# Edge layers of a graph network in units of eight groups, with one scan for the running sums

## The diff under test

The work goes in 98 units of eight groups, written out in full on every engine. VectorE's addition covers 1024 columns (two banks of PSUM and eight slots) and writes its result in PSUM in the order feature, then group. Relu and weight are one instruction on it, in place. The running sums of the eight groups are one scan over 1024 columns: its factor is `same` (as bf16, spread over the features by ScalarE), with 0 at the first group of each unit, so that the scan starts anew for each feature; what comes over from the unit before is added to the first group by a small instruction ahead. ScalarE then copies the sums back to the order of `run_tab`. It no longer copies the edge attributes ahead of the transpose. The ring has two halves of eight slots in place of four quarters.

```diff
@@ in gine_prep and ahead of it
         run = area(o + 3 * J, RUN * D)
+        inner = area(38000, J)
...
-                        link(nc.vector.memset(run, 0.0))
...
                         link(nc.vector.memset(same_nat[:, 0:1], 0.0))
+                        link(nc.vector.tensor_copy(inner, same_nat))
+                        link(nc.vector.memset(inner[:, ::8], 0.0))
...
-QUADS = J // 4
+UNIT = 8
+UNITS = J // UNIT
 
 def gine_edges():
 
     with ExitStack() as ph:
-        s0, s1, s2, s3 = dma_sems("slot0", "slot1", "slot2", "slot3")
+        s0, s1 = dma_sems("slot0", "slot1")
         out0, out1 = dma_sems("run_out0", "run_out1")
-        staged, tr_done, copied, mm_done, z_done, m_done, run_done = fresh(
-            ph, "staged", "tr_done", "copied", "mm_done", "z_done", "m_done", "run_done")
-        slot_in, run_out = (s0, s1, s2, s3), (out0, out1)
-        stage = [ring[:, RUN * D + k * P:RUN * D + (k + 1) * P] for k in range(2)]
-        ea_T = [ring[:, RUN * D + (2 + k) * P:RUN * D + (3 + k) * P] for k in range(2)]
+        tr_done, copied, spread, mm_done, z_done, m_done, carried, run_done, row_done = fresh(
+            ph, "tr_done", "copied", "spread", "mm_done", "z_done", "m_done", "carried", "run_done", "row_done")
+        slot_in, run_out = (s0, s1), (out0, out1)
+        ea_T = [ring[:, RUN * D + k * P:RUN * D + (k + 1) * P] for k in range(2)]
+        sums_ft = [area(40048 + k * UNIT * D, UNIT * D) for k in range(2)]
+        inner_x = [area(40048 + (4 + k) * UNIT * D // 2, UNIT * D // 2).bitcast(BF) for k in range(2)]
         with nc.Block() as block:
             @block.gpsimd
             def _(pool):
-                for q in range(QUADS):
-                    if q >= 4:
-                        pool.wait_ge(z_done, q - 3)
-                    for k in range(4):
-                        slot = 4 * (q % 4) + k
+                for j in range(UNITS):
+                    later(pool, z_done, j - 1)
+                    for k in range(UNIT):
+                        slot = UNIT * (j % 2) + k
                         nc.gpsimd.indirect_dma_start(
                             out=ring[:, slot * D:(slot + 1) * D], out_offset=None, in_=h_tab,
-                            in_offset=bass.IndirectOffsetOnAxis(ap=src_nat[:, 4 * q + k:4 * q + k + 1], axis=0)).then_inc(slot_in[q % 4], 16)
+                            in_offset=bass.IndirectOffsetOnAxis(ap=src_nat[:, UNIT * j + k:UNIT * j + k + 1], axis=0)).then_inc(slot_in[j % 2], 16)
 
             @block.sync
             def _(sp):
-                with nc.sync.Fori(0, J // RUN) as i:
-                    for h in range(2):
-                        sp.wait_ge(run_done, RUN * i + 8 * h + 8)
-                        sp.dma_start(run_rows[:, bass.ds((RUN * i + 8 * h) * D, 8 * D)], run[:, 8 * h * D:8 * (h + 1) * D]).then_inc(run_out[h], 16)
+                for j in range(UNITS):
+                    sp.wait_ge(row_done, j + 1)
+                    sp.dma_start(run_rows[:, UNIT * j * D:UNIT * (j + 1) * D], run[:, j % 2 * UNIT * D:(j % 2 + 1) * UNIT * D]).then_inc(run_out[j % 2], 16)
                 for h in range(2):
-                    sp.wait_ge(run_out[h], 16 * J // RUN)
+                    sp.wait_ge(run_out[h], 16 * UNITS // 2)
 
             @block.scalar
             def _(act):
-                def sixteen(i):
-                    for u in range(2):
-                        later(act, tr_done, 2 * i + u - 1)
-                        nc.scalar.copy(stage[u], ea_nat[:, bass.ds((2 * i + u) * P, P)]).then_inc(staged, 1)
-                        act.wait_ge(tr_done, 2 * i + u + 1)
-                        later(act, mm_done, 4 * i + 2 * u - 2)
-                        nc.scalar.copy(ea_T[u], bank[6 + u][:, 0:P]).then_inc(copied, 1)
-                sixteen(0)
-                with nc.scalar.Fori(1, J // RUN) as i:
-                    sixteen(i)
+                def rows(j):
+                    act.wait_ge(run_done, j + 1)
+                    later(act, run_out[j % 2], 16 * (j // 2))
+                    nc.scalar.copy(run[:, j % 2 * UNIT * D:(j % 2 + 1) * UNIT * D].rearrange("p (t f) -> p t f", f=D), sums_ft[j % 2].rearrange("p (f t) -> p t f", t=UNIT)).then_inc(row_done, 1)
+
+                for j in range(UNITS):
+                    act.wait_ge(tr_done, j + 1)
+                    later(act, mm_done, j - 1)
+                    nc.scalar.copy(ea_T[j % 2], bank[6 + j % 2][:, 0:P]).then_inc(copied, 1)
+                    later(act, run_done, j - 1)
+                    nc.scalar.copy(inner_x[j % 2].rearrange("p (f t) -> p f t", t=UNIT), inner[:, UNIT * j:UNIT * (j + 1)].unsqueeze(1).to_broadcast([P, D, UNIT])).then_inc(spread, 1)
+                    if j > 1:
+                        rows(j - 2)
+                rows(UNITS - 2)
+                rows(UNITS - 1)
 
             @block.tensor
             def _(pe):
-                def sixteen(i):
-                    for u in range(2):
-                        pe.wait_ge(staged, 2 * i + u + 1)
-                        later(pe, copied, 2 * i + u - 1)
-                        nc.tensor.transpose(bank[6 + u][:, 0:P], stage[u], ident[:, :]).then_inc(tr_done, 1)
-                        pe.wait_ge(copied, 2 * i + u + 1)
-                        later(pe, z_done, 4 * i + 2 * u - 2)
-                        for k in range(2):
-                            nc.tensor.matmul(bank[2 * u + k][:, :], ea_T[u], w_blocks[:, k * 512:(k + 1) * 512], start=True, stop=True).then_inc(mm_done, 1)
-                sixteen(0)
-                with nc.tensor.Fori(1, J // RUN) as i:
-                    sixteen(i)
+                def turn(j):
+                    later(pe, copied, j - 1)
+                    nc.tensor.transpose(bank[6 + j % 2][:, 0:P], ea_nat[:, j * P:(j + 1) * P], ident[:, :]).then_inc(tr_done, 1)
+                turn(0)
+                for j in range(UNITS):
+                    if j + 1 < UNITS:
+                        turn(j + 1)
+                    pe.wait_ge(copied, j + 1)
+                    later(pe, z_done, j)
+                    for k in range(2):
+                        ins_ = nc.tensor.matmul(bank[k][:, :], ea_T[j % 2], w_blocks[:, k * 512:(k + 1) * 512], start=True, stop=True)
+                    ins_.then_inc(mm_done, 1)
 
             @block.vector
             def _(dve):
-                def z_of(k):
-                    return prod[:, k % 2 * 512:(k % 2 + 1) * 512]
-
-                def m_of(k):
-                    return pv[:, k % 2 * 512:(k % 2 + 1) * 512]
-
-                def runs(i, u, k):
-
-                    t = 16 * i + 4 * u + k
-                    slot = 4 * u + k
-                    dve.wait_ge(m_done, t + 1)
-                    later(dve, run_done, t)
-                    if k == 0 and u % 2 == 0:
-                        later(dve, run_out[u // 2], 16 * i)
-                    nc.vector.scalar_tensor_tensor(run[:, slot * D:(slot + 1) * D], run[:, (slot - 1) % RUN * D:((slot - 1) % RUN + 1) * D],
-                                                   same_nat[:, bass.ds(t, 1)], m_of(u)[:, k * D:(k + 1) * D], ALU.mult, ALU.add).then_inc(run_done, 1)
-
-                def step(i, u, behind):
-                    q = 4 * i + u
-                    dve.wait_ge(slot_in[u], 64 * (i + 1))
-                    dve.wait_ge(mm_done, q + 1)
-                    nc.vector.tensor_tensor(z_of(u), bank[u][:, :], ring[:, u * 512:(u + 1) * 512], ALU.add).then_inc(z_done, 1)
-                    for k in range(4):
-                        if behind:
-                            runs(i if u > 0 else i - 1, (u - 1) % 4, k)
-                        dve.wait_ge(z_done, q + 1)
-                        nc.vector.tensor_scalar(m_of(u)[:, k * D:(k + 1) * D], z_of(u)[:, k * D:(k + 1) * D], 0.0,
-                                                weight_nat[:, bass.ds(16 * i + 4 * u + k, 1)], ALU.max, ALU.mult).then_inc(m_done, 1)
-                for u in range(4):
-                    step(0, u, u > 0)
-                with nc.vector.Fori(1, J // RUN) as i:
-                    for u in range(4):
-                        step(i, u, True)
-                for k in range(4):
-                    runs(J // RUN - 1, 3, k)
+                msg = [psum[:, (1 + k) * UNIT * D:(2 + k) * UNIT * D] for k in range(2)]
+                by_feature = lambda t: t.rearrange("p (f t) -> p f t", t=UNIT)
+
+                def carry_in(j):
+                    dve.wait_ge(m_done, j + 1)
+                    if j > 0:
+                        dve.wait_ge(run_done, j)
+                        nc.vector.scalar_tensor_tensor(msg[j % 2][:, ::UNIT], sums_ft[(j - 1) % 2][:, UNIT - 1::UNIT], same_nat[:, UNIT * j:UNIT * j + 1],
+                                                       msg[j % 2][:, ::UNIT], ALU.mult, ALU.add).then_inc(carried, 1)
+
+                def sums(j):
+                    later(dve, carried, j)
+                    dve.wait_ge(spread, j + 1)
+                    later(dve, row_done, j - 1)
```

(16 more changed lines are left out.)

## What the kernel has to compute

```python
# part of a network of four graph layers on 3125 nodes and 100000 edges, 128 features;
# the change touches the edge half of this one (L = 3)
h = x @ W_enc + b_enc
ea = edge_attr @ W_ee + b_ee              # (100000, 16) @ (16, 128)
for i in range(L):
    m = relu(h[src] + ea) * edge_atten
    aggr = segment_sum(m, dst, num_segments=n)
    z = (1.0 + eps[i]) * h + aggr
    z = relu(batch_norm(z @ W1[i] + b1[i]))
    z = z @ W2[i] + b2[i]
    h = relu(z)
```

## The kernel as it stood

| what | before |
|---|---|
| time, median of 3 | 6588.83 us (6584.07 to 6598.26) |
| profiled execution: time, span | 6588.08 us, 6586.4 us |
| busy over the span: PE, DVE, ACT, POOL | 3348.3, 4190.0, 782.7, 4160.8 us |
| stretch 3500 to 3900 us (in an edge layer), busy: PE, DVE, ACT, POOL | 155.45, 222.90, 19.95, 303.38 us |
| same stretch: granted TensorE clock, DMA share | 0.59, 0.32 |
| gather of line 1232: least, median, longest | 938, 944, 1082 ns |
| running sum of one group, line 1289 (DVE), mean | 351 ns |
| first gather of the first edge layer, end of the last one of that layer | 2975.5 us, 3963.46 us |

### Profiler output for the unedited kernel

The page is one execution under the profiler, slowest core; times in us unless marked ns, Lnnn a source line. Parts: engine busy times, 40 slices in busy tenths (PEclk is TensorE's granted clock), DMA queues, the critical chain, the costliest instruction groups (busy, mean ns, idle before and its releaser), DMA issues. The chain is left out here.

```text
span 6586.4 us, 68765 instructions
## 1 busy us (share of the span) xinstructions
PE 3348.3 (51%) x13796; PEld 2062.4 (31%) x13796; DVE 4190.0 (64%) x9506; ACT 782.7 (12%) x2777; POOL 4160.8 (63%) x4239
## 2 busy tenths in 40 slices
PE   3477777746777776553333333433333333333363
PEld 2355555535655555231111111111111111111221
DVE  5577777766777777554555554555554555555597
ACT  0122222201222221000000001000001000000121
POOL 0477777736777775207777776777776777776220
PEclk7677777776777777775655666666556655565586
DMA  0476666627666664543333332333332333333241
GB/s 21 143 204 197 199 196 199 186 78 201 196 195 199 200 195 113 220 128 102 103 103 106 103 103 84 103 106 104 103 106 81 106 103 103 106 103 100 112 159 60
DMA packets 539777, 877.81 MB, mean 133 GB/s; under 512 B 85125, under 2 KB 382577, under 8 KB 531358
## 3 DMA queue, kind: packets, MB, share of 16 engines
q0 software_dynamic: 167968, 479.61, 23.6%
q1 hardware_dynamic: 371576, 395.35, 19.1%
HBM read 553.95 MB, written 320.67 MB: 133 GB/s over the span
## 5 line engine op out<-in xcount | busy, mean ns | idle before, releaser
L1232 POOL DMA_INDIRECT big<-h_tab,big x2352 | 2245.3, 955 | 808.1 <-issue 808.1
L1268 PE MATMUL psum<-big 128*128 128x512 f32 x1176 | 1089.0, 1081 | 1782.5 <-DVE big L1296 1780.4
L635 POOL DMA_INDIRECT big<-kv_tab,big x1664 | 1642.9, 987 | 535.4 <-issue 498.9
L1296 DVE TENSOR_TENSOR big<-psum,big 128x512 f32<-128x512 f32 x588 | 406.7, 692 | 1335.7 <-DMA big<-h_tab,big 1326.0
L1268 PEld LDWEIGHTS psum<-big 128*128 128x128 f32 x1176 | 344.6, 323 | 2360.3 <-issue 1336.9
L764 PE MATMUL psum<-big 128*128 128x136 f32 x3328 | 714.0, 367 | 489.3 <-DVE big L822 308.4
L1289 DVE SCALAR_TENSOR_TENSOR big<-big 128x128 f32<-128x128 f32 x2352 | 825.8, 351 | 23.4
L764 PEld LDWEIGHTS psum<-big 128*128 128x128 f32 x3328 | 612.9, 259 | 586.0 <-issue 558.5
L1301 DVE TENSOR_SCALAR big<-big 128x128 f32<-128x128 f32 x2352 | 705.6, 300 | 0.6 <-issue 0.3
L712 PE MATMUL psum<-big 128*128 x4992 | 587.9, 266 | 107.5 <-DVE big L793 107.2
L720 PE MATMUL psum<-big 128*128 128x128 bf16 x1408 | 568.2, 404 | 96.2 <-ACT big L674 46.5
(11 more groups left out here) (385 smaller groups left out, 3000.8 us busy)
## 6 DMA issues: line engine op xcount, KB each, us to landing
run_tab<-big SPq DMA_DIRECT2D x294, 512.0 KB, 2.8
snap_tab<-big SPq DMA_DIRECT2D x176, 448.0 KB
item_tab<-big SPq DMA_DIRECT2D x208, 272.0 KB
big<-loc_tab SPq DMA_DIRECT2D x104, 512.0 KB, 4.5
big<-h_tab,big POOLq DMA_INDIRECT x2352, 2.5
big<-kv_tab,big POOLq DMA_INDIRECT x1664, 3.6
snap_tab<-big SPq DMA_DIRECT2D x176, 52.0 KB
kv_tab<-big SPq DMA_DIRECT2D x10, 640.0 KB, 2.9
```

What stands on the lines that cost most here:

```text
L635: nc.gpsimd.indirect_dma_start(out=kv[:, b % SLOTS, k, :], out_offset=None, in_=kv_tab, in_offset=bass.IndirectOffsetOnAxis(ap=src_item[:, ...
L1232: nc.gpsimd.indirect_dma_start(out=ring[:, slot * D:(slot + 1) * D], out_offset=None, in_=h_tab, in_offset=bass.IndirectOffsetOnAxis(ap=sr ...
L1268: nc.tensor.matmul(bank[2 * u + k][:, :], ea_T[u], w_blocks[:, k * 512:(k + 1) * 512], start=True, stop=True).then_inc(mm_done, 1)
L1296: nc.vector.tensor_tensor(z_of(u), bank[u][:, :], ring[:, u * 512:(u + 1) * 512], ALU.add).then_inc(z_done, 1)
```

## On the chip

Slower: a run takes 0.57% more time than it did.

| what | before | after |
|---|---|---|
| time, median (range) | 6588.04 us (6583.82 to 6598.26) | 6626.73 us (6618.71 to 6633.47) |
| ratio after to before, 95% interval | | 1.0057 (1.0046 to 1.0068) |
| span of the profiled execution | 6586.4 us | 6627.8 us |

The kernel became 39 us slower. These are the costliest groups of the page of the kernel after; they answer to the earlier trace rows.

What follows compares the result with a forecast made beforehand. The prediction took GpSimd's gather issue to bound the edge layers, with VectorE's work hidden beside it. It summed 6588.8 + 14 (layer tails) - 24 (shorter gathers) to about 6579 us, range 6556 to 6604 us.

Steps and rivals of the forecast that it cites:

- GpSimd sets the pace, and the regrouping lies beside its gathers, so by itself it brings nothing.: Edge layers: a gather every 1.25 to 1.26 us; VectorE's unit, 5.2 us for 6.6 us, hides beside 10 us of gathers.
- The end of a layer costs 4.7 us more, 14 us in all.: Last addition to node stage: longer VectorE chain and a ScalarE copy add about 4.7 us a layer, 14 us in all.
- VectorE's part: Layer's tail: scan, relu, carry-in and another scan after the last addition, 7.8 us of VectorE in place of 4.5 us.
- ScalarE's strided copy: Layer's tail: ScalarE's copy after the last scan adds 1.3 us.
- The prediction's own terms, 3.3 and 1.3 us: Layer's tail: VectorE's growth from 4.5 to 7.8 us, and ScalarE's copy of 1.3 us; claimed together as about 4.7 us.
- The gathers get shorter, 945 ns instead of 955 ns, 24 us.: GpSimd's 2352 gathers: without the tensor_scalars of line 1301 their mean falls to 945 ns, giving back 24 us.
- A scan of 1024 columns takes 2.3 us, relu times weight 1.25 us.: VectorE's work per unit: instruction times estimated from smaller ones, about 2.3 us for the scan, 1.25 us for relu times weight.
- The way to the other side that was named: Edge-layer gathers keep 955 ns because strided additions disturb them too; only the tail remains: 6603 us. No separate chance given.
- the sum of the prediction: Whole kernel: 14 us more at the layer ends and 24 us less in the gathers, from 6588.8 to about 6579 us.

## Afterwards

### Why the prediction missed

The prediction was 6579 us, 10 us faster, and the kernel became 39 us slower. The main cause of the loss is that the change counts the gathers on two semaphores of eight each, where there were four of four. With this and the waits that go with it put in the kernel before, the time was 6630.87 us against 6597.71 us for the kernel before on the same chip (ratio 1.0049, 1.0032 to 1.0066). With four semaphores put back in the kernel after, and one more wait, it was 6589.92 us against 6597.71 us (ratio 0.9986, 0.9977 to 0.9996). Of these two only the semaphores matter: alone they gave 6582.33 us and no pause, the wait alone 6633.91 us and all the pauses, beside 6583.81 us for the kernel before (one execution each). In the kernel after, GpSimd stands still for 2.1 to 3.1 us ahead of every 112th gather, 18 times, 46 us in all beyond the usual 0.3 us.

Step by step, with what the prediction said in few words first:

- *GpSimd sets the pace, and the regrouping lies beside its gathers, so by itself it brings nothing.* The first half was right: in every version the time follows GpSimd's gathers and the layer ends. The second half is the step that failed. It weighed the durations of VectorE's instructions against the gathers, and took the 0.3 us between two gathers as fixed; what the regrouping did to the gathers' own semaphores was put at nothing without a reason. The runs showed 46 us of pauses in its place. No wait in the program explains a pause: the late gather is the second of its eight, the wait on the addition stands ahead of the first, and that one started on time. A pause ends 1.80 us after the last of the eight gathers before has landed, in all four kernels that have pauses (the kernel after, the same with the addition in plain order, the same with a second wait, and the kernel before with two semaphores), while VectorE's addition beside it took 0.69, 1.23 or 1.88 us. So it hangs on the landing and not on VectorE.
- *The end of a layer costs 4.7 us more, 14 us in all.* The mechanism was right and the size too small: from the last addition to the node stage 7.73 us became 13.63 us, 5.9 us more, 17.6 us over three layers. VectorE's part was put at 7.8 us and took 8.5 us, since the strided addition takes 1.88 us and not 1.25 us, and the small carry-in instruction 0.44 us and not 0.35 us; ScalarE's strided copy was put at 1.3 us and took 2.02 us. (The prediction's own terms, 3.3 and 1.3 us, add to 4.6 us.)
- *The gathers get shorter, 945 ns instead of 955 ns, 24 us.* Right: 944 ns, 26 us. In the kernel before, single gathers took up to 1.08 us; in the kernel after none took over 0.96 us. With the old loops and instructions and the new semaphores the mean was 955 ns again, so it isn't the semaphores. That it is the tensor_scalars (relu and weight of one group, 2352 of them, which the change takes away) rests on the trace of the kernel before: all 331 gathers of over 962 ns ran partly beside one, and none of the 843 that ran beside none took longer than 962 ns. No run took the tensor_scalars away alone. The Trainium skill, "SBUF — State Buffer", section "SBUF: two separate sides", says that GpSimd can't write the descriptors of its DMAs while VectorE runs an instruction in a mode that takes the port pair both share, until that instruction ends. The direction agrees, though no trace here shows the mode of an instruction; the delays here were at most 0.14 us (1082 to 944 ns), less than half of a tensor_scalar of 300 ns.
- *A scan of 1024 columns takes 2.3 us, relu times weight 1.25 us.* They took 2.29 and 1.21 us, close to what was forecast. The Trainium skill, "DVE: opcode table, instruction layouts, handler registers and perf-mode slots", section "Datapath and trigger behaviour", says that the built-in scan runs at half throughput; the traces agree, with 2286 ns beside 1232 ns for the plain addition of the same 1024 columns.
- The way to the other side that was named, gathers that stay at 955 ns and 6603 us, didn't happen, and the loss that came was not among the ways named. Instruction fetches of the written-out loops, a rival formed after the result, aren't it either: the versions with four semaphores have the same written-out loops and no pause, and the kernel before with two semaphores has its old loops and all 18.

Without the pauses the sum of the prediction comes out: it said -10 us (+14 and -24), and the kernel after with four semaphores and the second wait differs from the kernel before by -9 us (-15 to -3 us by its interval). Its layer ends cost +16 us and its gathers' durations give -26 us. That its two errors of size, some 2 us each, cancel is luck.

What stays open is why two semaphores do this and three or four do not, and why at every 112th gather. The traces record no instruction and no wait of GpSimd in the pause. With a ring of three thirds of eight slots in the kernel after, three semaphores of eight gathers and GpSimd's wait one unit further back, there was no pause, and the time was 6590.82 us against 6597.71 us. So what matters is not eight on one alone; whether it is the number of semaphores, how soon one is used again, or that ring and that wait, was not separated.

### What to carry to other kernels

When GpSimd's gathers set the pace, a change of VectorE's work is judged by what it does to them: their duration, their order, and the semaphores they are counted on. When groups are made larger, keep the number of semaphores that the gathers rotate over; the consumer can wait on two of them, and that cost nothing that could be measured here (6582.33 us beside 6583.81 us for the kernel before, one execution each). A small rise of "issue" idle time spread over thousands of instructions should be looked at one gap at a time: here it was 18 pauses at a regular distance and no rise anywhere else.

### What the runs showed of the hardware

- GpSimd's issue of indirect DMAs had a hidden pause of 2.0 to 3.2 us at every 112th gather of 128 rows when the gathers alternated between two semaphores in eights, in four kernels. With three semaphores of eight gathers or four of four no idle time was over 0.32 us.
- The end of these pauses follows the landing of the gathers: the late gather started 1.80 us after the last gather of the eight before had landed, at every pause of the four kernels. Where that one landed later, the pause was some 0.9 us longer (2.1 and 3.0 us).
- Gathers of 128 rows took 943 ns in the mean when they ran beside no tensor_scalar of 128 columns, and up to 1082 ns when they did; the tensor_scalars, 280 ns in the median, took over 320 ns only beside a gather (305 of 2352).
- An addition of 1024 columns from PSUM and SBUF took 1.88 us when its inputs were read with the group innermost, and 1.23 us in plain order. Relu times weight read the same strided order from PSUM alone in 1.21 us, in the version with the plain addition. ScalarE's reordering copy of 1024 columns in SBUF took 2.02 us, its spreading cast of as many to bf16 1.04 us.
